# A third PSUM bank for the attention scores

## The diff under test

The scores get a third PSUM bank. The banks are now taken in turn by a count that runs on over all blocks (jj) in place of the index within the block (j), so a score group waits for the exp of the group three before it. The tiles behind psc move up by one bank, so prt lies where ptG comes to lie and ptrA where pbc does; the first gate transposes therefore also wait for the last VectorE and ScalarE instructions of the second stage.

```diff
--- before.py
+++ after.py
@@ -403,12 +403,14 @@
             ln2 = Ea(nc.sbuf_tensor("ln2", [128, 2, D], BF16))
             ln2Ts = Ea(nc.sbuf_tensor("ln2Ts", [128, 2, D], BF16))
             psc = [Ea(nc.psum_tensor("psc0", [128, 512], F32)),
-                   Ea(nc.psum_tensor("psc1", [128, 512], F32))]
+                   Ea(nc.psum_tensor("psc1", [128, 512], F32)),
+                   Ea(nc.psum_tensor("psc2", [128, 512], F32))]
             pctx = Ea(nc.psum_tensor("pctx", [128, 1536], F32))
             ptrA = Ea(nc.psum_tensor("ptrA", [128, 1024], BF16))
             prt = Ea(nc.psum_tensor("prt", [128, 512], F32))
 
             q_ld = [None] * 8
+            sc_seq = []
             xr_ld = [None] * NT
             mask_done = {}
             ctx_done = [None] * NT
@@ -528,16 +530,18 @@
                 blk.sync(a2_sync_q)
 
                 for j in range(JN):
-                    def a2_pe_sc(pe, g2=g2, j=j, JN=JN):
+                    jj = len(sc_seq)
+                    sc_seq.append((g2, j))
+
+                    def a2_pe_sc(pe, g2=g2, j=j, JN=JN, jj=jj):
                         if j == 0:
                             pe.wait_ge(sQb[g2 % 2].h, q_ld[g2])
-                        if j >= 2:
-                            pe.wait_ge(sAc.h, V["exp_%d_%d" % (g2, j - 2)])
-                        elif g2 >= 1:
-                            pe.wait_ge(sAc.h, V["exp_%d_%d" % (g2 - 1, 4 * g2 - 2 + j)])
+                        if jj >= 3:
+                            pg, pj = sc_seq[jj - 3]
+                            pe.wait_ge(sAc.h, V["exp_%d_%d" % (pg, pj)])
                         for kd in range(KD):
                             mm = pe.matmul(
-                                psc[j % 2][:],
+                                psc[jj % 3][:],
                                 arena[:, kd * 4096 + j * 128:kd * 4096 + j * 128 + 128],
                                 qbuf[:, g2 % 2, kd, :],
                                 start=(kd == 0), stop=(kd == KD - 1))
@@ -546,10 +550,10 @@
                             V["sc_last_%d" % g2] = sPe.n
                     blk.tensor(a2_pe_sc)
 
-                    def a2_ac_exp(s, g2=g2, j=j):
+                    def a2_ac_exp(s, g2=g2, j=j, jj=jj):
                         s.wait_ge(sPe.h, V["sc_%d_%d" % (g2, j)])
                         V["exp_%d_%d" % (g2, j)] = sAc.inc(
-                            s.activation(probsT[:, j, :], psc[j % 2][:],
+                            s.activation(probsT[:, j, :], psc[jj % 3][:],
                                          AF.Exp, scale=1.0 / 32.0))
                     blk.scalar(a2_ac_exp)
 
@@ -770,6 +774,9 @@
             def emit_c_gates(g):
                 def c_pe_gT(pe, g=g):
                     pe.wait_ge(sVe.h, gates_done[2 * g + 1])
+                    if g == 0:
+                        pe.wait_ge(sVe.h, a2_ve_end)
+                        pe.wait_ge(sAc.h, a2_ac_end)
                     if g >= 1:
                         pe.wait_ge(sVe.h, V["gT2cp_%d" % (g - 1)])
                     for tl in range(2):
```

## What the kernel has to compute

```
x: 8 x 4096 x 1024 float32, one batch element per core
h = layernorm(x);  q, k, v = h Wq^T, h Wk^T, h Wv^T
x = x + softmax(causal(q k^T / 32)) v                  # one head of width 1024
y = layernorm(x)
logits = cosine(y, centroids) + y w_route^T            # 8 experts
gates = softmax over the two largest logits
x = x + sum_e gates_e * (gelu(y w1_e + b1_e) w2_e + b2_e)   # width 512 each
```

## The kernel as it stood

| | us |
|---|---|
| time, median of 3 runs | 2328.82 (2327.94 to 2328.98) |
| the profiled execution, time | 2330.88 |
| its span on the slowest core | 2329.3 |
| spans of the 8 cores | 2323.8 to 2329.3 |
| TensorE matmuls busy (PE) | 1934.6 (83%) |
| VectorE busy (DVE) | 645.4 (28%) |
| ScalarE busy (ACT) | 540.2 (23%) |
| score matmuls busy (L539, 1152 of them) | 270.8, mean 399 ns |
| mean granted TensorE clock of the slowest core | 0.911 |

### Its profile

One profiled execution on the slowest core, in us unless ns is written; L12 is line 12 of the kernel. 1 busy time (PEld: TensorE's weight loads), 2 busy tenths in 40 slices (PEclk: granted clock), 3 DMA queues, 4 the chain that ended last, 5 costly groups with the idle time before them and its releaser, 6 DMA issues.

```text
span 2329.3 us, 32989 instructions; the slowest of 8 cores (2323.8 to 2329.3 us)
## 1 busy us (share of the span) xinstructions
PE 1934.6 (83%) x12448; PEld 1145.9 (49%) x12448; DVE 645.4 (28%) x1654; ACT 540.2 (23%) x1204; POOL 126.8 (5%) x161
## 2 busy tenths in 40 slices
PE   3888888856668879898945399999999999999998
PEld 2666666632323334344424155555555655555554
DVE  2222232125455253332341022222222222222221
ACT  2333333411111211212102022221112222222111
POOL 0000000001011010000020000000000000000000
PEclk9999999977878999999978699999999999999999
DMA  8211122022222131111149611111110111111100
GB/s 158 71 55 55 55 56 61 30 95 88 75 100 86 33 100 64 46 64 46 46 112 169 112 37 46 46 46 46 46 46 15 42 46 37 46 46 46 46 19 19
DMA packets 41165, 142.82 MB, mean 61 GB/s; under 512 B 4114, under 2 KB 4114, under 8 KB 37938
## 3 DMA queue, kind: packets, MB, share of 16 engines
q0 software_dynamic: 25552, 73.42, 12.7%
q1 hardware_dynamic: 15458, 67.28, 9.2%
HBM read 113.44 MB, written 50.33 MB: 70 GB/s over the span
## 4 chain that ended last, share of the span: by engine, by line
PE 69%; DVE 12%; DMA 7%; issue 5%; ACT 3%; another core or an unknown queue 2%; DVEq 1%; POOL 1%; ACTq 0%; SPq 0%; POOLq 0%
PE ph L850 21%; PE psc L539 10%; PE pout L896 10%; PE pout L898 10%; PE pqk L359 9%; PE pctx L589 4%; PE pctx L591 3%; DMA x_scr<-x2b 3%; DMA wqkv<-wvT 2%; DVE x2b L612 2%; DMA arena<-w1s 2%; DVE stt L249 1%; DVE scr L250 1%; DVE stt L615 1%
## 5 line engine op out<-in xcount | busy, mean ns | idle before, releaser
L850 PE MATMUL ph<-ln2Tg,arena 128*128 128x256 bf16 x4096 | 493.6, 286 | 37.4 <-DMA arena<-w1s 35.3
L850 PEld LDWEIGHTS ph<-ln2Tg,arena 128*128 128x128 bf16 x4096 | 389.3, 102 | 144.6 <-issue 45.1
L896 PE MATMUL pout<-arena,hT 128*128 128x512 bf16 x1024 | 389.9, 381 | 61.5 <-DMA b_s<-b 41.0
L868 ACT ACTIVATE hT<-ph,b_s 128x256 bf16<-128x256 f32 x512 | 242.9, 474 | 844.0 <-PE ph L850 844.0
L898 PE MATMUL pout<-arena,hT 128*128 128x512 bf16 x1024 | 389.6, 381 | 0.0
L359 PE MATMUL pqk<-xlnT,wqkv 128*128 128x256 bf16 x2048 | 260.2, 294 | 73.0 <-ACT qstage L377 60.6
L539 PE MATMUL psc<-qbuf,arena 128*128 128x512 bf16 x1152 | 270.8, 399 | 50.4 <-ACT probsT L552 42.8
L359 PEld LDWEIGHTS pqk<-xlnT,wqkv 128*128 128x128 bf16 x2048 | 213.9, 105 | 120.0 <-issue 77.7
L877 DVE TENSOR_TENSOR hT<-hT,gbc 128x256 bf16<-128x256 bf16 x512 | 149.7, 292 | 381.7 <-ACT hT L868 381.7
L589 PE MATMUL pctx<-arena,probsT 128*128 128x512 bf16 x528 | 209.9, 398 | 53.1 <-DVE x2b L612 53.1
L539 PEld LDWEIGHTS psc<-qbuf,arena 128*128 128x128 bf16 x1152 | 116.3, 102 | 201.6 <-issue 80.6
(11 more groups left out here) (91 smaller groups left out, 1071.1 us busy)
## 6 DMA issues: line engine op xcount, KB each, us to landing
xbuf<-x SPq DMA_DIRECT2D x32, 512.0 KB, 3.5
xr<-x SPq DMA_DIRECT2D x32, 512.0 KB, 3.6
x_scr<-x2b POOLq DMA_DIRECT2D x32, 512.0 KB, 3.8
x2g<-x_scr SPq DMA_DIRECT2D x16, 1024.0 KB, 7.5
out<-outsb POOLq DMA_DIRECT2D x32, 512.0 KB, 3.0
qt_scr<-qstage POOLq DMA_DIRECT2D x16, 512.0 KB, 3.8
qbuf<-qt_scr SPq DMA_DIRECT2D x8, 1024.0 KB, 6.5
ln2t_scr<-ln2Ts POOLq DMA_DIRECT2D x32, 256.0 KB, 3.2
```

The source lines that it names most:

```text
L850: mm = pe.matmul(ph[hc % 2][:, 0:256], arena[:, kd * 4096 + hc * 128: kd * 4096 + hc * 128 + 128], ln2Tg[:, gc % 2, kd, :], start=(kd == 0 ...
L868: s.activation(hT[:, hc, :], ph[hc % 2][:, 0:256], AF.Gelu, bias=b1s[:, hc:hc + 1]))
L896: pe.matmul(pout[tl][:, 0:512], lhs, arena[:, b:b + 512], start=(hc == 0), stop=False)
```

## On the chip

The edit saved 0.61% of the run time.

The changed kernel takes 2316.69 us against 2330.92 for the kernel before, medians of runs taken side by side; its ratio to the kernel before is 0.9939, with a 95% interval from 0.9923 to 0.9955. That is 10 to 18 us less, and 14.2 at the middle. The profiled span of the slowest core went from 2329.3 to 2315.0 us. Some executions of every kernel ran 2 to 11% longer, with one half of the chip or both at a lower granted clock; the ratios leave these out and the medians do not, so where the two differ the ratio counts.

The account below looks back on a forecast made before the run. TensorE's wait for the first exp in the last seven score bursts, 42.8 us in all, was taken as the cost. 2328.8 - 12.1 = 2316.7, with 1 us for the clock, gave a forecast of 2315.8 us, between 2304 and 2321.

Parts of the forecast that it names:

- main term: At each of the last seven score bursts, one group of eight matmuls moves into TensorE's wait: 1.73 us each, 12.1 us.
- the gain reaches the end: Behind each burst, masks, context matmuls and weight loads shift earlier with it; TensorE's later x2b waits (48.8 us) stay.
- The rival outcome: An earlier burst end meets VectorE's backlog or an x2 store, the next context tile waits: 2329.5 us; "the same" had 0.05.
- The added waits of the gate transposes: Third stage: transposes held until the last tile's routing is done, about 1 us later, costing nothing because of the w1 wait.
- The clock: TensorE's granted clock of 0.73 for 10 us after each wait costs about 2.7 us a burst; most falls remain.
- the 1 us: Allowance taken for those clock falls after the seven bursts' waits that do not remain.
- All falls gone: Full clock behind all seven waits at the burst starts would give another 17 to 19 us.
- The remaining wait: TensorE's wait for the first exp in each of the last seven bursts shrinks to about 4.3 us.

## Review

### Why the prediction was right

The main cause of the measured gain is that one group of eight score matmuls in each of the last seven bursts now runs while TensorE would otherwise stand still for the first exp. The release of a burst is fixed by VectorE's and ScalarE's chain for the last token tiles: in the last burst it came 9.58 us behind the burst's first matmul before, 9.56 after, and 9.58 with five groups ahead of it. What runs ahead of it is free. With only this group made to wait again as before, all else of the change kept, the kernel took 2331.21 us against 2331.75 for the kernel before, so nothing is left of the gain without it.

- The size of the main term: the prediction took one group as 1.73 us, seven times, 12.1 us. The pieces of the chain behind the releases shrank from 234.05 to 221.76 us, by 12.3. This term was right.
- That the gain reaches the end: the prediction held that nothing behind the burst gives it back. TensorE's waits for x2b were 48.8 us before and 48.3 after, and what follows the last x2b takes 1143 us in both, in the mean of the cores. The rival outcome, in which a burst that ends early meets VectorE's backlog or a store still in flight, did not occur.
- The added waits of the gate transposes: predicted to hold these about 1 us longer and to cost nothing. Counted from the last x2b, the transposes came 5.5 us later, since before they ran ahead of the last tile's routing, but the gate broadcasts behind them only 0.8 us later. Both lie ahead of a wait of 22.1 us for w1, and cost nothing. The prediction had that cover from a wrong row: it took 1242.49 us as the end of the first expert matmuls' wait for w1, where that row is their second wait. The first ended at 1229.55, after 22.8 us of idle time, which carries the conclusion all the same.
- The clock: the prediction expected most of the falls behind the waits to remain and took 1 us for those that do not. The mean granted clock of the first 10 us was 0.776 before and 0.780 after, which over 70 us is 0.3 us, and the low clock cost 15.3 us in the score pieces before and 15.2 after; a second profile of the changed kernel gave 16.7. So most falls remained, as predicted, and no part of the 1 us is shown.
- All falls gone were put at another 17 to 19 us beyond the gain of the change. With five groups ahead of the release, and 0.79 us of idle time left in the last burst, all seven stretches ran at 1.00 and the sum of the score pieces held 15.3 us less of low clock. The term was mis-sized: 2.7 us a burst had been taken from one stretch cut just ahead of the release, where the mean of the seven first stretches is 10 x (1 - 0.776) = 2.2 us.
- The remaining wait was put at 4.3 us a burst and is 32.0 / 7 = 4.6.

The prediction was 2315.8 us (its terms add up to 2315.7) and 2316.69 was measured. That the two lie 0.9 us apart is in part luck: the kernel before took 2330.92 us when it was timed beside the change, 2.1 more than the 2328.82 that the sum started from, and the change took off 14.2 us and not 13.0. Of these 14.2 us, 12.3 are the score pieces. In the mean of the eight cores the profiled spans fell by 13.3 us, 12.9 of them in the second stage. The last 1 to 2 us aren't assigned: the interval of the ratio is 7 us wide, and the cores of one execution differ by 6.7 us in their span.

The Trainium skill, in "TensorE: Matmul & The Clock Gate", section "A second HAM failure mode: psum-queue depth-cycling", describes a kernel that cycles through PSUM banks, stands still briefly between groups of matmuls, and pays a re-warm cost between bursts. The traces here agree in the cost between bursts: 0.776 of full clock behind the waits, 1.00 once they are nearly gone. The standstill is longer here than the brief ones described there, one wait of 6.1 us a burst. The Trainium skill's "PSUM — Partial Sum Buffer", section "PSUM bank collisions raise a hardware error", says to guard PSUM by bank and not by address. The added waits of the gate transposes do so for the two banks that changed hands; no run here took them away.

### What to carry to other kernels

Where a producer stands still for a consumer that is held by another chain, a further buffer gains the work that it moves into the wait: find the release, see that it is fixed, and count the groups that can run ahead of it. Here each was worth 1.74 us a burst by its own time; the fourth and the fifth, with which the wait became short enough for the clock to hold, were worth 2.7 and 3.0 (18.9 and 21.0 us over seven bursts). A bank that idles just then (pctx, between two tiles of context) serves as well as a new one: with two of its banks lent to the fourth and fifth groups the kernel took 2279.08 us.

### What the runs showed of the hardware

In each of the last seven bursts TensorE waits for the first exp and then starts again, at the release. Whether its clock fell went with the idle time ahead of the release; how long it stayed down hardly did. Taken over all cores of the six profiled executions (the kernel before, the change twice, the third group waiting as before, four groups ahead, five groups ahead), and with the clock read over the first 10 us behind each release:

| idle time ahead of the release | waits | with a granted clock below 1.00 behind them |
|---|---|---|
| 0.15 to 2.45 us | 74 | 0 |
| 2.49 to 2.56 us | 16 | 8 |
| 2.67 to 7.36 us | 236 | 235 |

Where it fell, the 10 us had a granted clock of 0.70 to 0.87: 0.83 in the mean behind 2.49 to 3 us of idle time, 0.79 behind 3 to 4 us, 0.78 behind more than 6.5 us. On the profiled core of the change idle times of 3.62 to 5.63 us gave 0.72 to 0.83, no better for the shorter ones. So shortening the waits from 6.1 to 4.6 us in the mean gave nothing back by the clock. The next steps, to 2.3 us and then to under 1 us, gave back 9.0 and 7.7 us over the seven bursts of the profiled cores.
